# Another static order of the same pieces in the five engine programs of a delta-rule attention

### What is the reference?

```python
x = _layernorm(x + attn(x))        # 16 sequences of 128 rows, width 256
x = _layernorm(x + xattn(x, ctx))
x = _layernorm(x + ffn(x))

# attn: 32 value heads, 16 key heads, each 128 wide
qkv, z, a, b = x @ W_qkv.T, x @ W_z.T, x @ W_a.T, x @ W_b.T
mixed = silu(causal 4-tap convolution of qkv)
q, k, v = heads of mixed; q, k = l2norm(q) * DK ** -0.5, l2norm(k)
g, beta = -exp(A_log) * softplus(a + dt_bias), sigmoid(b)
def step(state, inp):
    state = state * exp(gt)
    kv = einsum('bhk,bhkv->bhv', kt, state)
    state = state + einsum('bhk,bhv->bhkv', kt, (vt - kv) * bt)
    return state, einsum('bhk,bhkv->bhv', qt, state)
o = scan of step over the rows
o = o * rsqrt(mean(o * o) + EPS) * norm_w * silu(z)
return o @ W_out.T
```

### What does the change do?

Only the table `ORDER` of the attention is replaced; `RAMP`, the pieces, their waits, buffers and banks stay. A lead that differs by one from before often means the same place, since the table is a ring and may be cut at another point.

```diff
--- before.py
+++ after.py
@@ -210,33 +210,32 @@
                (kq, "decay", 0, 7), (kq, "spill", 0, 7), (output, "weights", 0, -13), (solve, "prefetch", 0, -36)],
     }
     ORDER = {
-        "pe": [(solve, "last", 0, -1), (solve, "upd5", 0, 0), (vz, "v", 1, 0), (output, "ot", 1, -2), (solve, "pair", 0, 0),
-               (kq, "qq", 0, 8), (kq, "gram", 0, 8), (output, "oo", 0, -2), (vz, "turn", 0, 0), (output, "oo", 1, -2),
-               (solve, "u", 0, -1), (kq, "turn", 0, 8), (vz, "turn", 1, 0), (solve, "u", 1, -1), (kq, "proj", 0, 9),
-               (vz, "z", 0, 1), (output, "o", 0, -1), (vz, "v", 0, 1), (output, "o", 1, -1), (kq, "proj", 1, 9),
-               (solve, "z5", 0, 1), (vz, "z", 1, 1), (output, "ot", 0, -1)],
-        "act": [(solve, "z5", 1, 1), (solve, "prefetch", 0, 2), (vz, "silu", 0, 1), (vz, "z", 1, 1), (kq, "silu", 1, 9),
-                (output, "scale", 1, -1), (solve, "z6", 0, 0), (output, "round", 0, -1), (vz, "tap", 1, 1),
-                (kq, "square", 0, 9), (solve, "readout", 0, 1), (output, "round", 1, -1), (kq, "rows", 0, 9),
-                (elim, "turn", 0, 4), (vz, "silu", 1, 1), (vz, "scale", 0, 1), (solve, "u", 0, 0), (vz, "scale", 1, 1),
-                (kq, "tap", 0, 10), (solve, "u", 1, 0), (vz, "z", 0, 2), (output, "square", 0, 0), (vz, "tap", 0, 2),
-                (kq, "silu", 0, 10), (output, "square", 1, 0), (kq, "tap", 1, 10), (output, "scale", 0, 0),
-                (solve, "z5", 0, 2)],
-        "dve": [(kq, "diag", 0, 8), (kq, "norm", 0, 8), (output, "add", 0, -2), (kq, "inverse", 0, 8),
-                (output, "add", 1, -2), (kq, "coef", 0, 8), (kq, "minus", 0, 8), (kq, "qq", 0, 8), (kq, "factors", 0, 8),
-                (kq, "factors", 1, 8), (solve, "upd5", 1, 0), (kq, "factors", 2, 8), (solve, "upd5", 2, 0),
-                (kq, "conv", (0, 1), 9), (kq, "conv", (0, 2), 9), (kq, "conv", (0, 3), 9), (kq, "factors", 3, 8),
+        "pe": [(output, "o", 1, -2), (kq, "proj", 1, 8), (solve, "z5", 0, 0), (vz, "z", 1, 0), (output, "ot", 0, -2),
+               (solve, "upd5", 0, 0), (vz, "v", 1, 0), (output, "ot", 1, -2), (kq, "gram", 0, 8), (solve, "pair", 0, 0),
+               (output, "oo", 0, -2), (output, "oo", 1, -2), (kq, "qq", 0, 8), (vz, "turn", 0, 0), (solve, "u", 0, -1),
+               (solve, "u", 1, -1), (kq, "turn", 0, 8), (vz, "turn", 1, 0), (kq, "proj", 0, 9), (vz, "z", 0, 1),
+               (output, "o", 0, -1), (vz, "v", 0, 1), (solve, "last", 0, 0)],
+        "act": [(output, "scale", 0, -1), (solve, "z5", 0, 1), (solve, "z5", 1, 1), (vz, "silu", 0, 1), (vz, "z", 1, 1),
+                (output, "scale", 1, -1), (kq, "silu", 1, 9), (output, "round", 0, -1), (solve, "readout", 0, 1),
+                (vz, "tap", 1, 1), (kq, "square", 0, 9), (output, "round", 1, -1), (solve, "z6", 0, 1),
+                (solve, "prefetch", 0, 3), (elim, "turn", 0, 4), (vz, "silu", 1, 1), (vz, "scale", 0, 1),
+                (kq, "rows", 0, 9), (vz, "scale", 1, 1), (solve, "u", 0, 0), (kq, "tap", 0, 10), (vz, "z", 0, 2),
+                (solve, "u", 1, 0), (output, "square", 0, 0), (vz, "tap", 0, 2), (output, "square", 1, 0),
+                (kq, "silu", 0, 10), (kq, "tap", 1, 10)],
+        "dve": [(kq, "qq", 0, 8), (kq, "minus", 0, 8), (kq, "factors", 0, 8), (kq, "factors", 1, 8), (kq, "factors", 2, 8),
+                (kq, "conv", (0, 1), 9), (kq, "conv", (0, 2), 9), (solve, "upd5", 2, 0), (kq, "conv", (0, 3), 9),
                 (output, "var", 0, -1), (vz, "conv", (0, 1), 1), (vz, "conv", (0, 2), 1), (output, "var", 1, -1),
-                (vz, "conv", (0, 3), 1), (kq, "conv", (1, 1), 9), (kq, "conv", (1, 2), 9), (kq, "conv", (1, 3), 9),
-                (output, "gate", 0, -1), (solve, "upd5", 0, 1), (kq, "scan", 0, 9), (output, "gate", 1, -1),
-                (vz, "conv", (1, 1), 1), (solve, "upd6", 0, 0), (vz, "conv", (1, 2), 1), (vz, "conv", (1, 3), 1)],
-        "pool": [(elim, "rows", 4, 3), (output, "split", 1, -2), (vz, "split", 1, 0), (kq, "norm", 0, 8),
-                 (kq, "split", 0, 8), (vz, "split", 2, 0), (output, "split_wo", 0, -1), (elim, "rows", 0, 4),
-                 (elim, "rows", 1, 4), (kq, "split", 1, 8), (output, "rstd", 0, -1), (vz, "split", 3, 0),
-                 (output, "rstd", 1, -1), (elim, "rows", 2, 4), (elim, "rows", 3, 4), (vz, "split", 0, 1),
-                 (output, "split", 0, -1)],
-        "sp": [(kq, "weights", 0, 5), (vz, "weights", 0, -3), (elim, "store", 0, 1), (kq, "decay", 0, 5),
-               (output, "weights", 0, -7), (solve, "prefetch", 0, -2), (kq, "spill", 0, 5), (elim, "load", 0, 2)],
+                (vz, "conv", (0, 3), 1), (kq, "conv", (1, 1), 9), (kq, "factors", 3, 8), (kq, "conv", (1, 2), 9),
+                (kq, "conv", (1, 3), 9), (solve, "upd5", 0, 1), (output, "gate", 0, -1), (output, "gate", 1, -1),
+                (solve, "upd5", 1, 1), (vz, "conv", (1, 1), 1), (kq, "diag", 0, 9), (kq, "norm", 0, 9),
+                (vz, "conv", (1, 2), 1), (solve, "upd6", 0, 0), (kq, "inverse", 0, 9), (vz, "conv", (1, 3), 1),
+                (kq, "coef", 0, 9), (output, "add", 0, -1), (output, "add", 1, -1), (kq, "scan", 0, 9)],
+        "pool": [(vz, "split", 0, 0), (vz, "split", 1, 0), (output, "rstd", 0, -2), (output, "rstd", 1, -2),
+                 (elim, "rows", 3, 3), (elim, "rows", 4, 3), (output, "split", 0, -2), (output, "split", 1, -2),
+                 (kq, "norm", 0, 8), (kq, "split", 0, 8), (elim, "rows", 0, 4), (vz, "split", 2, 0), (elim, "rows", 1, 4),
+                 (output, "split_wo", 0, -1), (elim, "rows", 2, 4), (kq, "split", 1, 8), (vz, "split", 3, 0)],
+        "sp": [(elim, "load", 0, 1), (elim, "store", 0, 1), (solve, "prefetch", 0, -2), (vz, "weights", 0, -3),
+               (kq, "weights", 0, 5), (output, "weights", 0, -5), (kq, "decay", 0, 5), (kq, "spill", 0, 5)],
     }
 
     def span(start, count):
```

### What did one profiled run look like?

One profiled execution on the slowest core, in us unless ns is written; L12 is line 12 of the kernel. 1 busy time (PEld: TensorE's weight loads), 2 busy tenths in 40 slices (PEclk: granted clock), 3 DMA queues, 4 the chain that ended last, 5 costly groups with the idle time before them and its releaser, 6 DMA issues.

```text
span 2212.2 us, 51523 instructions
## 1 busy us (share of the span) xinstructions
PE 1938.7 (88%) x18726; PEld 1575.6 (71%) x18726; DVE 1738.2 (79%) x3985; ACT 1480.1 (67%) x3855; POOL 1181.0 (53%) x1828
## 2 busy tenths in 40 slices
PE   5548999999999999999999999998887798999995
PEld 4436887787888788887877888787776555666652
DVE  4779889988988988898898889886443567888863
ACT  3226777677767777777677677767666356888873
POOL 3175676857667585766758576675722212232221
PEclk9679999999999999999999999999999588999986
DMA  4436445454554545455455544544240200000000
GB/s 144 136 116 195 149 123 172 135 168 132 174 159 124 159 148 167 133 167 153 137 152 152 172 132 149 160 133 141 81 121 25 78 2 2 3 5 7 7 11 17
DMA packets 264092, 251.26 MB, mean 114 GB/s; under 512 B 201984, under 2 KB 209552, under 8 KB 263328
## 3 DMA queue, kind: packets, MB, share of 16 engines
q1 hardware_dynamic: 245408, 180.85, 26.0%
q10 hardware_dynamic: 18432, 67.12, 11.1%
HBM read 153.23 MB, written 94.67 MB: 112 GB/s over the span
## 4 chain that ended last, share of the span: by engine, by line
PE 31%; DVE 27%; POOL 25%; issue 8%; ACT 5%; DMA 3%; SPq 2%; DVEq 0%; ACTq 0%; POOLq 0%
POOL outer L413 9%; POOL blk L416 8%; DVE coup_out L937 6%; PE bank L657 6%; DVE read_out L939 5%; DVE conv_kq L860 5%; POOL gated_lo L440 5%; DVE conv_v L860 3%; PE bank L1368 3%; PE bank L1303 3%; PE bank L1383 3%; PE bank L468 3%; PE bank L1340 2%; POOL orstd L421 2%; DVE inv_r L952 2%
## 5 line engine op out<-in xcount | busy, mean ns | idle before, releaser
L413 POOL TENSOR_TENSOR outer<-blk 128x30 f32<-128x30 f32 (+14 forms) x480 | 289.5, 603 | 28.2
L860 DVE SCALAR_TENSOR_TENSOR conv_kq<-bank,taps,conv_kq 128x508 f32<-128x508 f32 (+2 forms) x384 | 282.8, 738 | 17.0 <-ACT conv_kq L699 8.0
L416 POOL TENSOR_TENSOR blk<-blk,outer 128x30 f32<-128x30 f32 (+14 forms) x480 | 274.7, 572 | 37.6
L860 DVE SCALAR_TENSOR_TENSOR conv_v<-bank,taps,conv_v 128x508 f32<-128x508 f32 (+2 forms) x384 | 283.1, 737 | 13.5 <-ACT conv_v L732 8.8
L421 POOL TENSOR_TENSOR orstd<-ovar,minus_half 128x4 f32<-128x4 f32 x128 | 129.1, 1009 | 301.1 <-DVE ovar L966 300.9
L468 PE MATMUL bank<-x_hi,vz_hi 128*128 128x512 f32 x512 | 182.5, 438 | 60.2 <-DVE conv_v L860 54.2
L1617 DVE TENSOR_REDUCE x_nmax<-bank 128x2 f32<-128x512 f32 x256 | 170.7, 682 | 73.4 <-PE bank L1340 71.0
L440 POOL TENSOR_TENSOR gated_lo<-gated,gated_hi 128x512 fp32r<-128x512 f32 x128 | 167.7, 1310 | 99.8 <-ACT gated_hi L784 99.8
L986 DVE TENSOR_TENSOR attn_acc<-bank,attn_acc 128x512 f32<-128x512 f32 x128 | 88.4, 691 | 136.2 <-PE bank L657 135.9
L657 PE MATMUL bank<-wo_hi,gated_hi 128*128 128x256 f32 x512 | 158.0, 309 | 33.3 <-POOL gated_lo L440 33.3
L937 DVE SCALAR_TENSOR_TENSOR coup_out<-bank,ncc,gamma 128x128 f32<-128x128 f32 x512 | 176.2, 344 | 8.9 <-DVE ncc L924 1.7
(11 more groups left out here) (196 smaller groups left out, 5611.1 us busy)
## 6 DMA issues: line engine op xcount, KB each, us to landing
decay_b<-decay_rows SPq DMA_DIRECT2D x64, 512.0 KB, 5.1
coup_spill<-coup_out SPq DMA_DIRECT2D x64, 512.0 KB, 5.0
read_spill<-read_out SPq DMA_DIRECT2D x64, 512.0 KB, 5.9
coup_in<-coup_spill ACTq DMA_DIRECT2D x64, 512.0 KB, 4.3
read_in<-read_spill ACTq DMA_DIRECT2D x64, 512.0 KB, 4.0
head_vz<-in_w_vz SPq DMA_DIRECT2D x16, 512.0 KB, 6.4
w_blocks<-coup_out SPq DMA_DIRECT2D x256, 32.0 KB, 1.7
blk<-w_blocks SPq DMA_DIRECT2D x16, 512.0 KB, 4.7
```

What stands on the lines that cost most here:

```text
L413: TT(part, blk[:, 0:r, r:r + 1].broadcast_to([P, r, wide]), blk[:, r:r + 1, r + 1:BLK].broadcast_to([P, r, wide]), ALU.mult).then_inc(e_st ...
L416: TT(blk[:, 0:r, r + 1:BLK], blk[:, 0:r, r + 1:BLK], part, ALU.add).then_inc(e_step, 1)
L860: return STT(acc[:, :, d:P], cur[:, :, 0:P - d], tap[:, 3 - d:4 - d], acc[:, :, d:P], ALU.mult, ALU.add)
```

### How fast was the old version?

| | before |
|---|---|
| median time, three runs | 2212.05 us (2211.71 to 2221.36) |
| profiled execution, its time / its span | 2214.01 us / 2212.2 us |
| TensorE busy over the span | 1938.7 us (88%) |
| VectorE busy | 1738.2 us (79%) |
| ScalarE busy | 1480.1 us (67%) |
| GpSimd busy | 1181.0 us (53%) |
| chain that ended last, by engine | PE 31%, DVE 27%, POOL 25%, issue 8%, ACT 5%, DMA 3% |

### What did the forecast say?

No engine was full, but TensorE's busy time bounded a step at some 22.6 us. Cutting hand-overs would take it from 24.27 to about 23.6 us: 0.6 us in about 55 steps, 33 us, giving 2180 us, range 2150 to 2215.

### What happened to the run time?

Faster: a run takes 3.1% less time than it did.

The kernel takes 2143.26 us (median of four runs, 2140.02 to 2148.68) against 2211.88 us before (four runs): a ratio of 0.9694, 95% interval 0.9644 to 0.9744. That is 68.6 us, 3.1%, twice the forecast.

The account below looks back on a forecast made before the run.

Parts of the forecast that it names:

- the places: Hand-overs closing an attention step: second split to W_out product 0.38 us, VectorE idle 1.75, TensorE's squared-q wait 0.67.
- its sum of what TensorE would still wait after the change: Attention step in the new order: about 0.5 us around convolutions, 0.4 before the k projection, some small ones.
- Nothing below some 22.6 us a step.: Middle of the attention: TensorE is busy 22.5 us a step, so reordering cannot go below some 22.6.
- In the middle of the attention one step takes 24.27 us.: Step before the change, read from one second-half addition to the next, 1003.72 - 979.45; about 1.8 us are hand-overs.
- The wait for the split: W_out product waits 0.38 us for GpSimd's second split, which comes after one more chunk of rows.
- TensorE waits of about 0.5 us around the convolutions.: Attention step after the change: a TensorE wait expected to remain, from following the new order with old durations.
- 0.4 us before the k projection, since the scan now precedes it.: Attention step after the change: TensorE expected to wait 0.4 us because the scan precedes the k projection on VectorE.
- A scan that holds up the second gating, and GpSimd's 2.51 us operation under it.: Step before the change: scan between the gatings delays the second; a GpSimd row operation meanwhile takes 2.51 us.
- If the products still end late, the scan falls between the last addition and the k projection, about 0.9 us a step beyond today's.: Strongest counter-case, in the attention step: the 2.5 us scan delays the k projection, time near 2260 us; slower had chance 0.13.
- The ends of the attention at zero.: Start and end of the attention, outside about 55 full steps: no saving counted.

### Why the prediction fell short

The forecast was 2180 us, 2150 to 2215; measured were 2143.26 us. The direction and the places were right, the size was half of the real one: 0.6 us a step was to be saved, and 1.364 us was. The step of the prediction that failed is its sum of what TensorE would still wait after the change, about 1.0 us a step; 0.23 us was left.

The words used here: in each step VectorE multiplies two halves by their gate (the gatings), GpSimd forms the low part of each gated half (the splits), TensorE multiplies each half by W_out (the products), and VectorE adds each to the sum (the additions). The scan is VectorE's running product of the decay factors. The elimination rows are GpSimd's work on the inverse, done in chunks between its other pieces.

**Main cause of the outcome.** TensorE hardly waits any more in the middle of the attention: its matmul waits fall from 1.73 to 0.15 us a step, the step from 24.341 to 22.977 us, and 48 such steps make 65.5 us, as much as the whole difference of the spans (65.3 us; the ends cancel). GpSimd's new order and that of the other four engines share it about equally:

- GpSimd's order. With it alone in the kernel before, the step took 23.596 us (0.745 us less) and the kernel 2163.35 us; with the old one alone put back into the kernel after, the step took 23.610 us (0.633 more) and the kernel 2182.22 us. TensorE's wait for the splits, 6.3 us in twelve steps before, is gone with the new order and 4.0 us with the old one put back. The elimination rows no longer stand between the two splits, and are still done early enough for ScalarE's transposing copy. That both count is borne out by moving just that one chunk behind the second split: two of the four kinds of step got shorter (24.2 to 23.5 and 24.6 to 23.9 us), but in the longest one the copy waited 4.85 us instead of 3.61 and the step took 25.9 to 27.8 us instead of 25.4; the time stayed at 2212.14 us.
- The order of the other four engines, in which TensorE's and VectorE's lists need each other. With the scan alone put back between the gatings the step took 23.620 us, 0.643 more. But the scan behind the additions is no gain in itself: with GpSimd's new order and TensorE's old one it took the step from 23.596 to 26.005 us, and TensorE's old order alone in the kernel after made it 25.828 us (2303.77 us).

**"Nothing below some 22.6 us a step."** Held. TensorE is now busy 197.99 of 200 us, 22.7 us of a step of 22.98.

**"In the middle of the attention one step takes 24.27 us."** This was read from a single step. The steps before run in a cycle of four, 23.1 to 25.4 us, so that it lay near the mean of 24.341 was luck. The wait for the split, read as 0.38 us in the same step, was 0.53 us a step in the mean and 1.2 us at most.

**"TensorE waits of about 0.5 us around the convolutions."** Mis-sized: 1.7 us in 12.7 steps, 0.13 us, against 0.75 us before. GpSimd's new order alone left 12.2 us in 12.3 steps, and the kernel after with GpSimd's old order has 3.0 us in 12.3; so the other four engines' order removed this wait. Which move in it did is open.

**"0.4 us before the k projection, since the scan now precedes it."** Here the overlap was wrong: TensorE's weight load waits there 1.6 us in 12.7 steps, 0.13 us. Between the products' end and that projection TensorE has the q sum, two turns and the u products to do, from 982.59 to 985.89 us, 3.3 us; the end of the additions and the scan (to 985.78) fit under it. Together, the estimate left TensorE about 1.0 us of waits a step and the chip 0.23. So 23.6 us was forecast and 22.98 measured, and 33 us became 65.

**"A scan that holds up the second gating, and GpSimd's 2.51 us operation under it."** Right as a mechanism. The page "SBUF — State Buffer" of the Trainium skill, section "Who interferes with whom", says that a VectorE instruction with two inputs in SBUF contends with a GpSimd instruction that reads SBUF, and calls the shared ports an exclusive lock. The trace agrees: the row operation that started 0.45 us into the scan took 2.51 us against 0.65 for its neighbours, and ended 0.44 us behind the scan. After, in the step shown, the scan lies over a split of k weights, which takes 2.58 us there and 0.74 elsewhere.

**"If the products still end late, the scan falls between the last addition and the k projection, about 0.9 us a step beyond today's."** The danger was real and its condition right, though it did not come true here. Both kernels with the scan behind the additions and TensorE's old order ran into it (2308.19 us with GpSimd's new order and no other change, 2303.77 us with the new order on all four engines but TensorE), and paid more than 0.9 us: 1.7 and 1.5 us a step above the kernel before.

**"The ends of the attention at zero."** Nearly: 5.9 us lost at the start, 2.8 and 2.9 us gained later.

**Open.** TensorE's new order alone in the kernel before, and ScalarE's old one in the kernel after, were not measured. The new orders of ScalarE and SyncE were not separated from those of TensorE and VectorE, nor were the single moves in TensorE's list.

### What carries over to other kernels?

In a static schedule over several in-order engines, follow the chain of one step through the engine that is idle most, too: GpSimd was 69% busy, and yet its order alone was worth 0.745 of the 1.364 us a step, for filler work stood between two pieces that the fullest engine waited for. A filler has two deadlines, behind the pieces it must not delay and ahead of its own reader; moving it past one only can give the gain back at the other. Lists that belong together are to be changed together: a move that is worth 0.64 us a step with one order of the partner engine cost 2.4 us with another, so a move tested alone may be rejected wrongly. And a step read once may be one of a cycle: mark each step by an operation that occurs once in it and list the distances.

### What was not expected of the hardware?

A step made of some 90 pieces on five engines ran at 22.98 us with TensorE busy 99% of the time and its granted clock at 1.00 in that stretch, so the hand-overs between engines cost TensorE almost nothing where the producer is ahead.

A wait can cost more than its length. With one row chunk moved behind the second split, TensorE waited 2.40 us for ScalarE in every fourth step. In the 3.93 us from the end of one such wait its granted clock was 0.57, with 0.50 (1.2 GHz) at the lowest, and the step took 27.53 us; behind another of the same length it stayed at 1.00, and the step took 25.94 us. What decided between the two is not shown.
